# A message-passing network: GpSimd's transfers written out, four turns per pass of the edge network's loops, and a chain moved into four steps

## The chip, the cores and the metric

The kernel runs on one core of a Trainium2 chip. The metric is device time of one execution in microseconds (us). A core has five engines with their own instruction streams: TensorE (PE in the profile; its weight loads are PEld), VectorE (DVE), ScalarE (ACT), GpSimd (POOL) and SyncE (SP), which here only issues DMA transfers. They meet through semaphores alone.

## The reference

Four layers over a graph of 6250 nodes with 64 features and 200,000 edges sorted by destination; each layer ends with `x = layernorm(x + layer(x))`. Layer 0 sums messages `xw[etype, src]` of 16 relations by destination, layer 1 a mean of neighbours, layer 2 two graph convolutions. Layer 3 is the edge network:

```python
edge_input = concatenate([x[row], x[col], edge_attr, edge_weight / CUTOFF])   # 64 + 64 + 16 + 1
h = silu(edge_input @ ew1 + eb1)                                              # 128
m_ij = silu(h @ ew2 + eb2)
agg = segment_sum(m_ij, row, num_segments=6250)                               # by source
upd = silu(concatenate([x, agg]) @ nw1 + nb1) @ nw2 + nb2
```

All of it is float32.

## The kernel before

Edges are padded to 128 lanes of 1568, so an edge column is one edge on each of 128 partitions.

The first gather (`gather_pass` with l = 0) takes 28 chunks of 56 columns. GpSimd copies the chunk's indices (L583) and issues 56 indirect DMAs (L586), each fetching 128 rows of the relation table. VectorE scans each chunk into running sums (L613). Beside that VectorE, ScalarE and TensorE count matrices for the later layers (L788 to L866), and ScalarE fills the arrays `slots` and `q_starts` with zeros. `by_pairs` writes the first two chunks out and puts the others in a loop of two chunks a pass. GpSimd waits for the gathers and scans of the chunk before the last, as there are two buffers.

The edge network (`edge_mlp`) has 56 turns, c = 0 to 55. Edges come sorted by destination and are needed sorted by source, so each turn writes 28 columns, with all that an edge needs, into `slots` by indirect DMA (L1545, scatters by GpSimd), and reads groups of 4 tiles of 128 slots back in source order. Four turns after its start (LEAD) a turn c also handles 8 groups, one per step s = 0 to 7; the slots read in turn c need the scatters of chunk c - 1 landed. After the last turn 95 groups are left and run by a loop of 8 groups a pass.

In turn c the engines do this, each in its own order:

- SP waits for chain c, loads the q rows of chunk c + 2, waits for the scatters up to chunk c - 1, then loads slots (L1498, four buffers), one group a step.
- ScalarE casts the edge attributes of chunk c + 1 in steps 0, 2 and 4 (L1753; the first cast also waits until the scatters of chunk c - 1 have left its buffer), and has four evictions and activations in each step for the groups (L1762, L1768, L1780, L1774, the last one at the step's end).
- VectorE prepares chunk c + 1: the address block (`addresses`, L1561 to L1571), a chain of 28 links (`extend`, L1581, 128x128, each needing the one before), and two remainders (L1588) in steps 1 and 3, each needing a cast. For the groups it has lanes (L1593), one-hot rows (`hot`, L1599) of the group three steps back, and four additions (`add`, L1615) into `agg` of the group six steps back, at places that it loads into registers (`bins`) at every even step.
- TensorE runs, for each step, transposes (L1683), the combine of the group four steps back (L1729), layer 1 (L1690 to L1695), layer 2 (L1714, L1719) and the sources (L1706). Its combine of step s waits for VectorE's additions of step s, and VectorE's one-hot of step s for TensorE's combine of step s - 1. Its own loop has one turn a pass.
- GpSimd waits for all links and casts of chunk c (`wait_counts(pool, (links, ...), (part3, ...))`) and issues 28 scatters.

On VectorE the address block stands at the head of step 0, ahead of all else, and four links are interleaved with the four additions in each of steps 0 to 6. GpSimd's scatters are in `by_pairs`; SP, VectorE and ScalarE write turns 0 to 5, 54 and 55 out and loop over the others with two turns a pass, 24 passes.

Of the kernel before, what the change touches and what calls it, by code (L numbers as in the profile page):

```python
# [28 lines left out]
NCH = -(-E // (P * CH))  # L29
# [33 lines left out]
assert BT >= NT and WA * WB == BT * WT and NT % 4 == 1 and KT % (2 * WH) == 0  # L63
assert NCH % 2 == 0 and NCE % 2 == 0 and NH % 2 == 1
assert NBINS >= NT and UPTO[-1] == NCE and all(g * GR * P >= n * CE * P + NT * (P - 1) - P + 1 for n, g in zip(PART_TURNS, PART_GROUPS))
# [5 lines left out]
def gnn_kernel(nc, x, src, dst, etype, dst_t, attr_rows, rel_w, gcn_w, bias_rows, ew1, we, ew2, hid_b,  # L71
# [5 lines left out]
    with ctx, nc.allow_non_contiguous_dma(reason="columns of the edge lists"):  # L77
# [125 lines left out]
        def by_pairs(eng, n, body):  # L203

            for u in range(2):
                body(0, u, u, True)
            with eng.Fori(1, n // 2) as i:
                for u in range(2):
                    body(i, u, i * 2 + u, False)

        class Chain:
# [360 lines left out]
        def gather_pass(l, table, index, flag=None):  # L572
# [3 lines left out]
            with block:  # L576
                @block.gpsimd
                def _(pool):
                    def chunk(i, u, c, first):
                        if not first:  # L580
                            pool.wait_ge(gathered[u], (i + past) * (16 * CH))
                            pool.wait_ge(scanned[u], i + past)
                        nc.gpsimd.tensor_copy(get_rows[:, u, :], index[:, ds(c * CH, CH)]).then_inc(idx_ready[u], 1)  # L583
                        wait_counts(pool, (idx_ready[u], i + (past + 1)))
                        for k in range(CH):
                            nc.gpsimd.indirect_dma_start(G[u][:, k, :], None, table, rows(get_rows[:, u, k:k + 1]))\  # L586
                                .then_inc(gathered[u], 16)
                    only_if(pool, flag, lambda: by_pairs(pool, NCH, chunk))
                    if l == 0:
                        nc.gpsimd.iota(cross[:, :], pattern=[[1, NP]], base=0, channel_multiplier=0,  # L590
                                       allow_small_or_imprecise_dtypes=True).then_inc(counted, 1)
# [845 lines left out]
        def edge_mlp():  # L1437
# [48 lines left out]
            with block:  # L1486
                @block.sync
                def _(sp):
# [37 lines left out]
                    turn(LEAD // 2, 1, LEAD + 1, 1, False, True)  # L1526
                    with sp.Fori(LEAD // 2 + 1, NCE // 2 - 1) as i:
                        for u in range(2):
                            turn(i, u, i * 2 + u, i * 2 + (u - LEAD), False, True)
                    for u in range(2):  # L1530
# [9 lines left out]
                @block.gpsimd  # L1540
                def _(pool):
                    def chunk(i, u, c, first):
                        wait_counts(pool, (links, (c + 1) * LINKS), (part3, c + 1))
                        for k in range(CE):
                            nc.gpsimd.indirect_dma_start(slots, rows(put_at[:, u, k:k + 1]), RB[u][:, k, :], None)\  # L1545
                                .then_inc(put[u], 16)
                    by_pairs(pool, NCE, chunk)
                    for u in range(2):
                        pool.wait_ge(put[u], 16 * CE * (NCE // 2))

                @block.vector
                def _(dve):
# [64 lines left out]

                    CHAIN = CE // GR
                    ADD_LAG = 6

                    def block_slots(m, first, count=BLOCK, last=False, i=None, c=None, v=None):
# [3 lines left out]
                        def there(k):  # L1625
                            return m is not None and (k >= 0 or not first) and not (last and k >= REST)
                        at = ()
                        for s in range(count):
                            if c is not None and s == 0:
                                addresses(i, c, v)  # L1630
                            if c is not None and s in (1, 3):
# [4 lines left out]
                            if there(k) and k % 2 == 0:  # L1636
                                at = bins(m, k, 2 if there(k + 1) else 1)
                            for j in range(GR):
                                if c is not None and s < CHAIN:
                                    extend(i, c, v, s * GR + j)  # L1640
                                if there(k):
                                    add(m, k, first and k < 2, j, at[k % 2 * GR + j])
                                if j == 1 and there(s - 3):
                                    hot(m, s - 3, first and s - 3 < 2)
# [20 lines left out]
                    turn(LEAD // 2, 1, LEAD + 1, 1, False, True)  # L1665
                    with dve.Fori(LEAD // 2 + 1, NCE // 2 - 1) as i:
                        for u in range(2):
                            turn(i, u, i * 2 + u, i * 2 + (u - LEAD), False, True)
                    for u in range(2):
# [74 lines left out]
                def _(act):  # L1744
# [51 lines left out]
                    turn(LEAD // 2, 1, LEAD + 1, 1, False, True)  # L1796
                    with act.Fori(LEAD // 2 + 1, NCE // 2 - 1) as i:
                        for u in range(2):
                            turn(i, u, i * 2 + u, i * 2 + (u - LEAD), False, True)
                    for u in range(2):  # L1800
# [163 lines left out]
```

## Time and profile before

| | us |
|---|---|
| median of 3 runs | 6179.6 (6175.5 to 6185.0) |
| the profiled execution | 6185.8 |
| its span | 6184.1 |
| TensorE busy | 4007.3 (65%) |
| VectorE busy | 3990.5 (65%) |
| ScalarE busy | 2299.6 (37%) |
| GpSimd busy | 3334.4 (54%) |

The page's slices are 154.6 us each; slices 2 to 15 are the first gather, 23 to 37 the edge network with scatters, the last three what follows. A timeline row gives the start, the duration, the work, its output and input, how often, and in brackets the idle time of the engine ahead of it with what ended it; "issue" means that nothing which the profile shows was waited for. PEclk is the granted TensorE clock as a share of full speed.

### The profile page before, as it was taken

To read this page: it belongs to the slowest core of one execution; us is meant where nothing else is said; L and a number is where in the kernel's file an instruction comes from. 1 tells how busy PE (TensorE), PEld (TensorE's weight loads), DVE (VectorE), ACT (ScalarE), POOL (GpSimd) and SP (SyncE) were. 2 spreads that over 40 slices of the span, in tenths; PEclk is the share of its full clock that TensorE was granted. 3 is DMA by queue.
4 is the path that set the end of the run, shared out by engine and by line. 5 is a ranking of instruction groups with operands and counts; after the bars stand their busy time and mean duration, and the time that the engine had idled before them with its cause. 6 is when DMAs were issued, how large, how long until landed. Compare 5 with 4: busy or idle time off the path is not lost. (4 is left out here: it accounts for less than half of the span.)

```text
span 6184.1 us, 128246 instructions
## 1 busy us (share of the span) xinstructions
PE 4007.3 (65%) x33555; PEld 3027.3 (49%) x33556; DVE 3990.5 (65%) x13566; ACT 2299.6 (37%) x4845; POOL 3334.4 (54%) x3285
## 2 busy tenths in 40 slices
PE   6733333333333333396797219988898898889997
PEld 2411111111111112396797117777777777777886
DVE  1568888888888886687685335555555555555444
ACT  2144444443333332000001115555555555555554
POOL 0477777777777776100000577766767777667000
PEclk6556666666766666698897559999999999999998
DMA  6277666666666664487593346655655555555332
GB/s 231 76 263 240 224 224 224 225 224 227 227 227 227 227 227 143 182 335 296 236 376 114 131 151 193 197 184 190 197 192 195 195 190 190 189 195 172 94 89 70
DMA packets 547642, 1235.07 MB, mean 200 GB/s; under 512 B 203028, under 2 KB 243853, under 8 KB 510078
## 3 DMA queue, kind: packets, MB, share of 16 engines
q1 hardware_dynamic: 258268, 621.42, 30.0%
q10 hardware_dynamic: 160290, 406.74, 17.5%
q0 software_dynamic: 128608, 202.58, 10.5%
q14 instruction: 423, 3.47, 0.2%
q8 instruction: 53, 0.87, 0.1%
HBM read 617.24 MB, written 626.78 MB: 201 GB/s over the span
## 5 line engine op out<-in xcount | busy, mean ns | idle before, releaser
L1545 POOL DMA_INDIRECT slots<-wide_buf,key_flat x1568 | 1579.9, 1008 | 666.6 <-issue 609.3
L586 POOL DMA_INDIRECT wide_buf<-rel_table,get_rows x1568 | 1632.0, 1041 | 553.7 <-issue 532.5
L842 PE MATMUL PS<-xt 128*128 128x392 bf16 x2496 | 721.8, 410 | 1248.6 <-DVE xt L818 1214.4
L842 PEld LDWEIGHTS PS<-xt 128*128 128x128 bf16 x2496 | 202.4, 109 | 1677.1 <-DVE xt L818 1544.2
L818 DVE TENSOR_SCALAR xt<-lane,key_rel 128x392 bf16<-128x392 f16 x2496 | 815.1, 327 | 0.0
L1076 PE MATMUL PS<-xt,wide_buf 128*128 128x192 bf16 x7203 | 599.7, 247 | 192.9 <-DVE xt L1105 192.1
L1729 PE MATMUL PS<-xt 128*128 128x128 f32 x4024 | 615.6, 299 | 125.5 <-DVE cross L1615 124.6
L1076 PEld LDWEIGHTS PS<-xt,wide_buf 128*128 128x128 bf16 x7203 | 599.1, 142 | 193.6 <-DVE xt L1105 192.7
L866 ACT CAST node<-PS 128x392 bf16<-128x392 f32 x832 | 385.4, 480 | 723.8 <-PE PS L842 712.7
L1599 DVE TENSOR_TENSOR xt<-key_flat,xt 128x512 f32<-128x512 bf16 x503 | 346.9, 690 | 463.0 <-PE PS L1729 462.8
L1581 DVE SCALAR_TENSOR_TENSOR wide_buf<-wide_buf,same 128x128 f32<-128x128 f32 x1567 | 549.4, 351 | 145.8 <-issue 140.7
L1615 DVE TENSOR_TENSOR cross<-cross,PS 128x128 f32 x2012 | 566.0, 281 | 85.5 <-issue 37.5
L814 DVE TENSOR_SCALAR xt<-count_bf,key_flat 128x128 bf16<-128x128 bf16 x2496 | 607.4, 243 | 0.0
L1719 PE MATMUL PS<-ew_s,xt 128*128 128x128 f32 x4024 | 603.6, 295 | 0.0
L613 DVE TENSOR_TENSOR_SCAN wide_buf<-PS,wide_buf 128x56 f32<-128x56 f32 x1792 | 402.7, 311 | 297.7 <-DMA wide_buf<-rel_table,get_rows 297.7
L1729 PEld LDWEIGHTS PS<-xt 128*128 128x128 f32 x4024 | 522.5, 203 | 145.6 <-DVE cross L1615 139.2
L1780 ACT ACTIVATE xt<-PS 128x512 f32<-128x512 f32 x503 | 300.3, 597 | 743.5 <-PE PS L1719 743.5
L1719 PEld LDWEIGHTS PS<-ew_s,xt 128*128 128x128 f32 x4024 | 505.6, 197 | 119.2 <-issue 119.2
L1430 POOL DMA_INDIRECT q_starts<-wide_buf,start_row x49 | 59.7, 1219 | 917.0 <-ACT wide_buf L1342 902.4
L852 ACT ACTIVATE xt<-count_bf,node 128x128 bf16<-128x128 bf16 x1568 | 477.7, 389 | 21.6 <-ACT node L866 20.7
L1706 PE MATMUL PS<-bits,node 128*128 128x128 bf16 x6036 | 430.6, 222 | 0.0
L1768 ACT ACTIVATE bits<-PS 128x512 bf16<-128x512 f32 x503 | 301.6, 600 | 294.6 <-PE PS L1690 294.6
(269 smaller groups left out, 5349.8 us busy)
## 6 DMA issues: line engine op xcount, KB each, us to landing
wide_buf<-counts SPq DMA_DIRECT2D x147, 1568.0 KB, 8.6
slots<-zeros ACTq DMA_DIRECT2D x28, 6656.0 KB
xt<-slots SPq DMA_DIRECT2D x503, 364.0 KB
q_starts<-zeros ACTq DMA_DIRECT2D x28, 3584.0 KB
wide_buf<-q_starts SPq DMA_DIRECT2D x56, 1792.0 KB
counts<-node ACTq DMA_DIRECT2D x52, 1568.0 KB, 5.7
sums<-wide_buf SPq DMA_DIRECT2D x28, 1792.0 KB
rel_table<-wide_buf ACTq DMA_DIRECT2D x49, 512.0 KB, 2.6
```

Source lines behind the costliest of these rows:

```text
L586: nc.gpsimd.indirect_dma_start(G[u][:, k, :], None, table, rows(get_rows[:, u, k:k + 1]))\
L814: ins = nc.vector.tensor_scalar(place_hot[b][:, j, :], count_bf[:, :], key_slot[:, q, w, 2 * j + 1:2 * j + 2], None, ALU.is_equal)
L818: ins = nc.vector.tensor_scalar(key_hot[b][:, j, :], lane[:, :], key_rel[:, w, j:j + 1], None, ALU.is_equal)
L842: ins = nc.tensor.matmul(PS[b][:, 0:WC], place_hot[b][:, j, :], key_hot[b][:, j, :], start=j == 0, stop=j == WJ - 1)
L852: ins = nc.scalar.activation(hot[b][:, k * P:(k + 1) * P], count_bf[:, :], ACT.Sign, bias=place_off[:, ds(c * CH + (s * HB + k), 1)])
L1076: ins = nc.tensor.matmul(PS[s % 4][:, 0:PARTS * F], bufs[s % 4].rearrange("p (d s) -> p s d", s=NT)[:, k, :], parts[:, k, :, :].rearrange( ...
L1545: nc.gpsimd.indirect_dma_start(slots, rows(put_at[:, u, k:k + 1]), RB[u][:, k, :], None)\
L1581: nc.vector.scalar_tensor_tensor(out=RB[v][:, k, 0:H], in0=above, scalar=same[:, ds(c * CE + k, 1)], in1=QD[v][:, k, :], op0=ALU.mult, op1 ...
L1615: nc.vector.tensor_tensor(agg[:, ds(at, P)], agg[:, ds(at, P)], AP[k % 2][:, tile_cols(j)], ALU.add)\
L1706: ins = nc.tensor.matmul(ZP[k % 2][:, tile_cols(j)], P3[:, ds(at[j] + a * NP, P)], OT[k % 2][:, tile_cols(j)], start=False, stop=j == GR - ...
L1719: ins = nc.tensor.matmul(Z2[k % 2][:, tile_cols(j)], h1[k % 2][:, tile_cols(j)], ew2_s[:, :], start=False, stop=j == GR - 1)
L1729: ins = nc.tensor.matmul(AP[k % 2][:, tile_cols(j)], hot_rows[k % 2][:, tile_cols(j)], msg[k % 2][:, tile_cols(j)], start=True, stop=True)
```

## The change

`straight` writes all chunks out in a row. GpSimd uses it in the first gather and for all scatters; `by_pairs` stays for the other engines in the gather, and for GpSimd in the later gathers, which don't run for these inputs. The edge network's loops of SP, VectorE and ScalarE take four turns a pass, 12 passes; TensorE's loop is as before. On VectorE the address block moves from the head of step 0 to step 1, behind its remainder, lanes and bins; the chain now has eight links in each of steps 1 to 3 (two per addition) and four in step 4. All instructions of the computation are the same ones.

```diff
+        def straight(n, body):
+
+            for c in range(n):
+                body(c // 2, c % 2, c, c < 2)
...
-                    only_if(pool, flag, lambda: by_pairs(pool, NCH, chunk))
+                    if l == 0:
+                        straight(NCH, chunk)
+                    else:
+                        only_if(pool, flag, lambda: by_pairs(pool, NCH, chunk))
...
-                    with sp.Fori(LEAD // 2 + 1, NCE // 2 - 1) as i:
-                        for u in range(2):
-                            turn(i, u, i * 2 + u, i * 2 + (u - LEAD), False, True)
+                    with sp.Fori(0, (NCE // 2 - LEAD // 2 - 2) // 2) as q:
+                        for u in range(4):
+                            turn(q * 2 + (LEAD // 2 + 1 + u // 2), u % 2, q * 4 + (LEAD + 2 + u), q * 4 + (2 + u), False, True)
...
-                    by_pairs(pool, NCE, chunk)
+                    straight(NCE, chunk)
...
                         for s in range(count):
-                            if c is not None and s == 0:
-                                addresses(i, c, v)
                             if c is not None and s in (1, 3):
                                 remainder(c, v, s // 2)
...
                                 at = bins(m, k, 2 if there(k + 1) else 1)
+                            if c is not None and s == 1:
+                                addresses(i, c, v)
                             for j in range(GR):
-                                if c is not None and s < CHAIN:
-                                    extend(i, c, v, s * GR + j)
+                                if c is not None and 1 <= s < 1 + CE // (2 * GR):
+                                    extend(i, c, v, (s - 1) * 2 * GR + 2 * j)
                                 if there(k):
                                     add(m, k, first and k < 2, j, at[k % 2 * GR + j])
+                                if c is not None and 1 <= s < 1 + CE // (2 * GR):
+                                    extend(i, c, v, (s - 1) * 2 * GR + 2 * j + 1)
+                                elif c is not None and s == 1 + CE // (2 * GR):
+                                    extend(i, c, v, (s - 1) * 2 * GR + j)
                                 if j == 1 and there(s - 3):
                                     hot(m, s - 3, first and s - 3 < 2)
```

The loops of VectorE and ScalarE change as SP's.

## Rows read from the trace of the kernel before

**Rows 1.** Stretches: us; PE, PEld, DVE, ACT, POOL busy; clock, DMA share, GB/s.
```profile
3741.00:5700.00 1959.00, 1764.68 (x15319) 1479.54 (x15319) 1145.33 (x4121) 1049.78 (x1718) 1383.87 (x1375) 0.94 0.59 191
5740.00:6100.00 360.00, 359.61 (x3320) 305.36 (x3321) 157.24 (x513) 199.78 (x340) 0.00 (x0) 0.99 0.30 89
```

**Rows 2.** Waits, 389 to 2400 us: engine, line, releaser, total us, times, longest.
```profile
POOL wide_buf L586 <- issue: 496.2, 1421, 5.3
DVE wide_buf L613 <- DMA wide_buf<-rel_table,get_rows: 290.3, 25, 12.6
```

**Rows 3.** Timeline of GpSimd, first gather: start us, duration, work, idle before it.
```profile
388.78 0.97 POOL L586 DMA_INDIRECT wide_buf<-rel_table,get_rows  x1 [0.75 <-POOL get_rows L583]
395.02 0.95 POOL L586 DMA_INDIRECT wide_buf<-rel_table,get_rows  x1 [5.26 <-issue]
...
2263.44 0.94 POOL L586 DMA_INDIRECT wide_buf<-rel_table,get_rows  x1 [5.14 <-issue]
```

**Rows 4.** Groups of instructions, 3741 to 5700 us: the scatters.
```profile
L1545 POOL DMA_INDIRECT slots<-wide_buf,key_flat x1375 | 1385.0, 1007 | 575.4 <-issue 549.3 <-DVE wide_buf L1581 25.0 <-ACT wide_buf L1753 1.2
```

**Rows 5.** Waits, 3741 to 5700 us.
```profile
DVE xt L1599 <- PE PS L1729: 281.4, 213, 4.4
...
PE PS L1729 <- DVE cross L1615: 124.1, 97, 4.8
```

**Rows 6.** Timeline of TensorE: turn 6, a quiet turn, turn 55.
```profile
3750.44 0.42 PE L1683 MATMUL PS<-key_flat,xt 128*108 128x128 bf16 x4 [3.28 <-DMA xt<-slots]
...
4585.98 0.39 PE L1683 MATMUL PS<-key_flat,xt 128*108 128x128 bf16 x4
...
4591.50 1.16 PE L1729 MATMUL PS<-xt 128*128 128x128 f32 x8 [0.94 <-DVE cross L1615]
...
4595.45 0.39 PE L1683 MATMUL PS<-key_flat,xt 128*108 128x128 bf16 x4
...
5703.23 0.39 PE L1683 MATMUL PS<-key_flat,xt 128*108 128x128 bf16 x4
```

**Rows 7.** Timeline of ScalarE and VectorE in that quiet turn, steps 0 to 2.
```profile
4586.77 1.40 ACT L1753 CAST wide_buf<-zeros 128x1428 bf16<-128x1428 f32 x1
4588.20 0.66 DVE L1588 TENSOR_TENSOR zeros<-zeros,wide_buf 128x476 f32<-128x476 f32 x1 [2.90 <-ACT wide_buf L1753]
...
4592.53 0.35 DVE L1581 SCALAR_TENSOR_TENSOR wide_buf<-wide_buf,same 128x128 f32<-128x128 f32 x1 [0.86 <-issue]
```

**Rows 8.** Timeline of VectorE: links without a loop; the address block's two ends.
```profile
3564.05 6.19 DVE L1581 SCALAR_TENSOR_TENSOR wide_buf<-wide_buf,same 128x128 f32<-128x128 f32 x16
...
4580.37 0.28 DVE L1561 TENSOR_SCALAR key_flat<-row_idx 128x28 int32 x1
...
4581.64 0.27 DVE L1593 COPY xt<-xt 128x4 f32<-128x4 f32 x1
```

**Rows 9.** Timeline around an end of VectorE's loop.
```profile
4545.07 0.18 DVE L1561 TENSOR_SCALAR key_flat<-row_idx 128x28 int32 x1 [5.45 <-issue]
4545.97 1.39 ACT L1753 CAST wide_buf<-zeros 128x1428 bf16<-128x1428 f32 x1
...
4550.32 2.06 PE L1729 MATMUL PS<-xt 128*128 128x128 f32 x8 [4.75 <-DVE cross L1615]
...
4555.91 0.39 PE L1683 MATMUL PS<-key_flat,xt 128*108 128x128 bf16 x4
```

**Rows 10.** Timeline of TensorE around turn 28's start.
```profile
4623.49 0.42 PE L1683 MATMUL PS<-key_flat,xt 128*108 128x128 bf16 x4 [2.07 <-DMA xt<-slots]
4626.31 2.07 PE L1729 MATMUL PS<-xt 128*128 128x128 f32 x8 [2.39 <-DVE cross L1615]
...
4633.70 0.64 PE L1683 MATMUL PS<-key_flat,xt 128*108 128x128 bf16 x4
...
4638.78 0.39 PE L1683 MATMUL PS<-key_flat,xt 128*108 128x128 bf16 x4
```

**Rows 11.** DMA queue of the instructions, 3741 to 5700 us: packets, MB, share.
```profile
q14 instruction: 146, 1.20, 0.2%
```

More of the change, by code:

```diff
@@ L63 @@
 assert BT >= NT and WA * WB == BT * WT and NT % 4 == 1 and KT % (2 * WH) == 0
-assert NCH % 2 == 0 and NCE % 2 == 0 and NH % 2 == 1
+assert (NCE // 2 - LEAD // 2) % 2 == 0 and NCH % 2 == 0 and NCE % 2 == 0 and NH % 2 == 1
 assert NBINS >= NT and UPTO[-1] == NCE and all(g * GR * P >= n * CE * P + NT * (P - 1) - P + 1 for n, g in zip(PART_TURNS, PART_GROUPS))
@@ L1616, in add @@
                             .then_inc(added, 1)
-                    CHAIN = CE // GR
+                    assert CE % (2 * GR) == GR
                     ADD_LAG = 6
@@ L1665, in _ @@
                     turn(LEAD // 2, 1, LEAD + 1, 1, False, True)
-                    with dve.Fori(LEAD // 2 + 1, NCE // 2 - 1) as i:
-                        for u in range(2):
-                            turn(i, u, i * 2 + u, i * 2 + (u - LEAD), False, True)
+                    with dve.Fori(0, (NCE // 2 - LEAD // 2 - 2) // 2) as q:
+                        for u in range(4):
+                            turn(q * 2 + (LEAD // 2 + 1 + u // 2), u % 2, q * 4 + (LEAD + 2 + u), q * 4 + (2 + u), False, True)
                     for u in range(2):
@@ L1796, in _ @@
                     turn(LEAD // 2, 1, LEAD + 1, 1, False, True)
-                    with act.Fori(LEAD // 2 + 1, NCE // 2 - 1) as i:
-                        for u in range(2):
-                            turn(i, u, i * 2 + u, i * 2 + (u - LEAD), False, True)
+                    with act.Fori(0, (NCE // 2 - LEAD // 2 - 2) // 2) as q:
+                        for u in range(4):
+                            turn(q * 2 + (LEAD // 2 + 1 + u // 2), u % 2, q * 4 + (LEAD + 2 + u), q * 4 + (2 + u), False, True)
                     for u in range(2):
```

## The prediction

> **What bounds the kernel now.** I read the stretches first [rows 1]. In the part of the edge network in which edges are scattered TensorE is busy 1764.7 of 1959 us at a granted clock of 0.94; behind the last scatter it is busy 359.6 of 360. The first gather is another matter.
>
> There GpSimd waits for nobody: the idle time ahead of its gathers is put down to issue, while VectorE waits 290 us for gathered rows [rows 2]. The timeline shows what the issue time is [rows 3]: 0.30 us between any two gathers, and once per pass of the loop 5.1 to 5.3 us, one gather after the pass began. There are 13 such gaps from 395.0 to 2263.4. The first two chunks, written out already, have none. So GpSimd bounds this stretch.
>
> In the edge network it takes more care. One scatter takes 1.007 us plus 0.30, so a chunk of 28 takes 36.6 us [rows 4]. TensorE needs 39 matmuls per group, and in the last stretch of [rows 1] it runs 3320 of them in 360 us, which is 4.2 us a group and 33.6 a turn of 8. But from the start of turn 6 to that of turn 55 pass 1952.8 us, 39.9 a turn [rows 6]. Neither is the bound alone: GpSimd waits 25 us for VectorE's chain [rows 4], VectorE 281 us for TensorE, and TensorE 124 for VectorE's additions [rows 5]. I take one quiet turn apart, because the change rearranges exactly this.
>
> **A step with four links, as it is.** Step 0 of turn 27 starts on TensorE at 4585.98 (transposes of L1683). ScalarE's first cast follows its last activation of the step before, 4586.77 to 4588.17, and only then VectorE may run the remainder that opens its step 1, at 4588.20 [rows 6, 7]. TensorE's combine (L1729) of step 1 starts at 4591.50, having waited 0.94 for VectorE's last addition. So VectorE's part took 3.3 us: 0.66 the remainder, 2.6 four links and four additions with the one-hot among them. So the order is: step 0 + 2.2 us, VectorE's work, combine. After that combine the next step starts 3.95 later [rows 6].
>
> **A step with eight links, as it will be.** Three prices are needed.
> - The address block, from its first instruction to the next one behind it, is 4580.37 to 4581.64, 1.27 us [rows 8]. It moves from step 0 to behind the remainder of step 1.
> - One link behind another: 16 in 6.19 us, 0.387 each, in code without a loop [rows 8]. A link followed by an addition takes 0.50 together in the loop, 2.6 less some 0.6 for the one-hot, over four pairs. So link, addition, link is 0.50 + 0.39 = 0.89. Inside the loop a link behind a link can't be dearer than the 0.50 of a pair by much; below it can't be under 0.27, the start of an addition behind a link. I take 0.40.
> - Register loads for the bins ahead of even steps, 0.86 [rows 7]. They are there already.
>
> Step 1, counted from the remainder's start R: 0.66 + 1.27, then 4 x 0.90 plus 0.6 for the one-hot, less the eighth link that TensorE doesn't need (about 0.4): the last addition ends at R + 5.7 instead of R + 3.3. With R = step 0 + 2.2 the combine starts 8.0 after step 0, instead of 5.5. Without any wait it would be 4.5. So step 1 costs 3.5 us over the floor (now about 1). Step 2: 0.3 to the end of the eighth link, 0.86 and again 3.8: combine behind combine 4.9, which is 0.7 over 4.2. Step 3 has the second remainder, which waits for a cast in ScalarE's step 2: 1.1 over the floor. Step 4 has four links and no remainder and stays below 4.2; steps 5 to 7 and 0 have none. A quiet turn is then 33.6 + 3.5 + 0.7 + 1.1 = 38.9 us. This is longer than GpSimd's 36.6, so the scatters wait for the chain, and the chain is done three steps earlier without anybody using it. The slots of a turn are there before TensorE wants them.
>
> **TensorE's clock.** Each such turn has one idle stretch of TensorE of about 3.4 us ahead of the combine of step 1. In the rows, a wait of 4.75 us is followed by a combine of 2.06 us where 1.16 is normal, half speed (1.2 for 2.4 GHz), and the next step starts 5.6 behind it instead of 3.95: 1.6 lost [rows 9]. A pair of waits, 2.07 and 2.39 with 0.4 us of work between them, loses 3.4 in its own step (4626.31 to 4633.70, less 3.95) and 0.9 in the next: 4.3 [rows 10]. A wait of 0.94 loses nothing [rows 6]. For 3.4 us I take 2.9, between 1.6 and 4.3. The slowed step is longer than VectorE's 4.9, so the 0.7 of step 2 is absorbed in it, and step 3 pays that 0.7 back, as its remainder comes from a cast behind the slow step: 41.8 us.
>
> **The ends of VectorE's loop.** Now one every second turn: 5.45 us before its address block, and TensorE waits 4.75 for the additions [rows 9]. With four turns a pass there are 12 ends. In the new order step 0 has neither addresses nor links, so VectorE is done 2.8 us after step 0 began, and TensorE waits 2.4; the rest of the gap lies under the cast for which step 1 waits anyway. The combine of step 1 then starts 8.6 after step 0 without and 9.9 with a slowed clock, 5.4 over the floor, and with 1.8 for step 3 the turn is 33.6 + 5.4 + 1.8 = 40.8. So (3 x 41.8 + 40.8) / 4 = 41.5 a turn.
>
> **The loops of SP and ScalarE.** Where SP's loads come late, they wait for landed scatters or the chain, and with turns above 36.6 they come early: nothing. ScalarE shows no gap at an end of its loop: where VectorE has its 5.45 us, ScalarE's cast starts without idle time ahead of it, at 4545.97 [rows 9]. I count nothing, and keep the gap of VectorE's loop as the upper bound for a body twice as long (rival 3).
>
> **GpSimd written out, edge network.** Its loop gaps and SP's wait for scatters leave the path, but what is late next is VectorE's step 1. They are part of the 39.9 that is replaced. Early turns are an exception: until TensorE has fallen behind, three turns run at the scatters' pace, some 37 us.
>
> **The sum**, against the profiled execution of 6185.8 us (span 6184.1).
> - First gather: 13 gaps of 5.15 less the ordinary 0.30: 63. VectorE has 290 us of waiting over 25 chunks there, 11.6 each, of which 2.4 go, so it doesn't take over.
> - Turns 6 to 54: 3 x 37 + 46 x 41.5 = 2020, against 1952.8: + 67.
> - Turns 4 and 5, where TensorE waits for scatters: one loop gap, - 2.
> 6185.8 - 63 + 67 - 2 = 6188. The median of the runs is 6.2 below the profiled one, so 6182. What the gather gives back, the crowded steps take.
>
> **Rivals.**
> 1. The clock doesn't fall for a single wait of 3.4 us. Rows for it: a wait of 0.94 costs nothing, and no row has a lone wait between that and 4.75. Against: the pair with 4.5 us lost more than the lone 4.75. Turns are 38.9 (39.5 with a loop end), mean 39.05: 111 + 46 x 39.05 = 1907, - 46; with - 65 the time is 6069. If it falls in half of the turns, about 6125.
> 2. The intended case: the eight links find room in VectorE's waits for TensorE (281 us, 5.7 a turn), and the turn is GpSimd's 36.6 to 36.9. Then - 145 - 65: 5970. Against it stands the order of R: the waits lie ahead of the one-hots of steps 5 to 0, not in step 1, which starts only when the cast is through.
> 3. Slower: ScalarE's loop, with a body of four turns, gets a gap at its end as VectorE's has. It stands ahead of the first cast, so R moves from + 2.2 to + 7.5, the combine of step 1 to 13.3, against 9.9 (turn with a loop end and slowed clock). 3.4 to 4.6 each, 12 ends, 41 to 55: 6230. It decides from the point where ScalarE's wait is longer than the 2.4 us that TensorE waits for VectorE in the same step. For it: VectorE's gap is there [rows 9] and ScalarE's body doubles. Against: in the edge stretch the instruction queue moved 1.20 MB over some 24 passes, 49 KB each [rows 11], so only some engines fetch their bodies anew, and ScalarE waits nowhere for it.
> The Trainium skill ("Runtime: NRT & Kernel Launch", Instruction fetch mechanics) says that instructions are prefetched in sequence in blocks, and that a taken branch to a block outside the two held ones must fetch it first. By that rule, VectorE's and GpSimd's gaps agree with the trace, and ScalarE's longer body can come to lie over a third block, which would give rival 3's 6230.
> 4. The written-out gathers get such gaps too, as nothing is looped but everything fetched: no gain in the first gather, 6245. Against: 112 written-out gathers have none [rows 3], and the chunk behind them starts after an ordinary 0.75.
>
> Other bounds: link behind link at 0.50 instead of 0.40 adds 0.4 a step to three steps, 1.2 a turn, + 55; at 0.27 - 70.
>
> **How the numbers follow.** My forecast, no change within some 35 us (own range 6145 to 6220): 0.48. Rival 1 in full or in part 0.20, rival 2 0.07, rival 3 0.15, rival 4 0.04, dearer links or something unseen 0.06. A measurement of this kernel tells 0.2% (12 us) from no change. Of my own case about 0.17 lies below 6170, 0.15 within, 0.16 above. Faster 0.17 + 0.20 + 0.07 = 0.44; same 0.17 with a remainder of the others; slower 0.39. The range 6065 to 6245 leaves out rival 2 and a little at both ends.
>
> **What would show it.** In the profile after: GpSimd's issue time ahead of L586 falls by about 63 us, and all that follows starts that much earlier. In the edge network TensorE's wait for VectorE's additions rises from 124 to 170 us or more, with one row of about 3.4 us per turn in step 1, followed by matmuls at half speed; the mean granted clock of the stretch falls below 0.94; scatters wait some 4 us a turn for the chain or the casts. A turn near 37 us proves rival 2, near 39 rival 1; idle time of 5 us on ScalarE ahead of L1753 every fourth turn proves rival 3. I am wrong from the start if the remainder of step 1 isn't held by the cast.

## The result, and the profile after

The changed kernel takes 6264.2 us (median of 4 runs, 6254.2 to 6268.6) against 6177.5 for the kernel before (4 runs): ratio 1.014, 95% interval 1.0128 to 1.0152. It is slower by 1.4%, 82 us above the forecast of 6182 and 19 above the end of its range. The profiled execution took 6254.2 us, its span is 6252.4.

Two dates split the difference of 68.3 us between the spans. Turn 6 starts at 3751.3 (before 3750.4), turn 55 at 5777.9 (before 5703.2). So the first part gains nothing, where the forecast had 65 us; turns 6 to 54 take 2026.6 us instead of 1952.8, where the forecast had 2020; what follows is 6 us shorter.

The fences below show lines picked out of a view; other lines between them are left out, also where no "..." stands.

The stretches of the profile after, columns as in [rows 1]:

```profile
3741.00:5700.00 1959.00, 1709.29 (x14758) 1430.89 (x14757) 1159.69 (x3958) 1008.90 (x1657) 1346.75 (x1330) 0.94 0.55 186
```

In the same 1959 us TensorE does 14,758 matmuls instead of 15,319, at the same granted clock of 0.94. Its idle time has grown from 194.3 to 249.7 us. Per turn that is 5.3 us in place of 4.0, so of the 1.5 us by which a turn is longer, 1.3 are waiting.

The first gather, waits of GpSimd from 389 to 2400 us, answering to [rows 2]:

```profile
POOL wide_buf L591 <- issue: 495.5, 1418, 5.3
```

and in the timeline two of the gaps, answering to [rows 3]:

```profile
394.37 0.95 POOL L591 DMA_INDIRECT wide_buf<-rel_table,get_rows  x1 [5.31 <-issue]
...
2267.39 0.94 POOL L591 DMA_INDIRECT wide_buf<-rel_table,get_rows  x1 [5.21 <-issue]
```

The transfers are written out, and nothing changed: 495.5 us for 496.2, a gap ahead of the same gathers, number 113 counted from 0 and every 112th after it, 13 in all.

Waits in the edge network, 3741 to 5700 us, answering to [rows 4, 5], behind them one line of the kernel before that the rows lack:

```profile
PE PS L1741 <- DVE cross L1623: 246.3, 105, 3.6
PE PS L1695 <- DMA xt<-slots: 3.4, 3, 2.4
DVE xt L1607 <- PE PS L1741: 265.9, 180, 3.9
DVE zeros L1596 <- ACT wide_buf L1765: 230.7, 84, 3.9
DVE xt L1601 <- issue: 67.1, 11, 6.5
POOL slots L1553 <- ACT wide_buf L1765: 197.2, 46, 8.3
```

```profile
PE PS L1683 <- DMA xt<-slots: 70.1, 28, 4.3
```

TensorE's wait for VectorE's additions has doubled, from 124.1 to 246.3 us. It hardly waits for slots any more, 3.4 us where it was 70.1. GpSimd now waits for the last cast, 4.3 us in most turns: it is no longer what sets the pace. The ends of VectorE's loop are the 11 waits at L1601, 6.1 us each; before, 20 waits of 5.3 to 6.2 us at L1561 were put down to issue.

A quiet turn (27, from 4613.91) and the loop's end ahead of it, from the timelines of TensorE, ScalarE and VectorE, answering to [rows 6, 7, 9]:

```profile
4570.89 0.17 DVE L1601 COPY xt<-xt 128x4 f32<-128x4 f32 x1 [6.43 <-issue]
4573.94 1.16 PE L1741 MATMUL PS<-xt 128*128 128x128 f32 x8 [3.54 <-DVE cross L1623]
4580.41 0.63 PE L1695 MATMUL PS<-key_flat,xt 128*108 128x128 bf16 x4
...
4613.91 0.39 PE L1695 MATMUL PS<-key_flat,xt 128*108 128x128 bf16 x4
4614.70 1.40 ACT L1765 CAST wide_buf<-zeros 128x1428 bf16<-128x1428 f32 x1
4616.13 0.66 DVE L1596 TENSOR_TENSOR zeros<-zeros,wide_buf 128x476 f32<-128x476 f32 x1 [3.65 <-ACT wide_buf L1765]
4618.11 0.39 PE L1695 MATMUL PS<-key_flat,xt 128*108 128x128 bf16 x4
4622.10 1.48 PE L1741 MATMUL PS<-xt 128*128 128x128 f32 x8 [3.60 <-DVE cross L1623]
4628.89 0.63 PE L1695 MATMUL PS<-key_flat,xt 128*108 128x128 bf16 x4
4633.36 0.39 PE L1695 MATMUL PS<-key_flat,xt 128*108 128x128 bf16 x4
4635.38 1.16 PE L1741 MATMUL PS<-xt 128*128 128x128 f32 x8 [1.64 <-DVE cross L1623]
```

VectorE can open step 1 only when the cast is through, at step 0 + 2.2 us; 5.9 us of its work follow; TensorE's combine starts 8.2 after step 0, having waited 3.60. The clock falls during it (1.48 us where 1.16 is normal), and from these transposes to the next 10.8 us pass. This is the forecast's picture (R = step 0 + 2.2, combine at 8.0, wait 3.4).

### The profile page after: what moved, and what is told of

It is laid out like the page before. It is cut to its first block and busy times, and to the rows that moved or that the text cites. A ratio compares the mean times of both kernels' runs of the same rounds, so it can differ in the third digit from the quotient of the medians.

```text
span 6252.4 us, 127962 instructions
## 1 busy us (share of the span) xinstructions
PE 4012.6 (64%) x33555; PEld 3031.2 (48%) x33556; DVE 4051.6 (65%) x13566; ACT 2296.0 (37%) x4845; POOL 3344.5 (53%) x3285
## 5 line engine op out<-in xcount | busy, mean ns | idle before, releaser
L1084 PE MATMUL PS<-xt,wide_buf 128*128 128x192 bf16 x7203 | 600.3, 247 | 192.6 <-DVE xt L1113 192.0
L1084 PEld LDWEIGHTS PS<-xt,wide_buf 128*128 128x128 bf16 x7203 | 599.6, 142 | 193.3 <-DVE xt L1113 192.6
```

The costliest lines, as they stand in the source:

```text
L1084: ins = nc.tensor.matmul(PS[s % 4][:, 0:PARTS * F], bufs[s % 4].rearrange("p (d s) -> p s d", s=NT)[:, k, :], parts[:, k, :, :].rearrange( ...
```

## The experiments

Ratios are to the kernel before on the same chip; one of 1.002 is 12 us. "Mean turn" is from the start of turn 6 to that of turn 55 over 49, in the timeline: 39.9 us before, 41.4 in the changed kernel.

### The parts alone: e1 to e4

**e1: only the written-out transfers** (gather and scatters, everything else as before).

```diff
-                    by_pairs(pool, NCE, chunk)
+                    straight(NCE, chunk)
```

> Only GpSimd's two streams are written out, loops and chain as before. Theory (the 5 us gap belongs to every 112th transfer of GpSimd, whether looped or not, since the changed kernel has it at transfers 113, 225, ... too): no change, 6177 +- 10 us, 13 gaps of 5.1 to 5.3 us in the first gather as before. Rival (a gap belongs to the loop's end in the edge network at least, and the changed kernel hides its removal): the scatters lose 7 us every fourth turn, up to 12 x 5 = 60 us faster.

Measured: 6177.2 us, ratio 1.0004 (0.9995 to 1.0013), mean turn 39.5. The gap of the first pass is there at its old place:

```profile
396.03 0.95 POOL L591 DMA_INDIRECT wide_buf<-rel_table,get_rows  x1 [5.18 <-issue]
```

All 13 gaps of the pass are there, of 5.1 to 5.2 us. The time is the theory's, and the scatters' gaps stay too (6.4 to 7.2 us from the third on). So the forecast's term of - 63 us is refuted with nothing else changed.

**e2: only the loops of four turns** on SyncE, VectorE and ScalarE.

> Only the loops of SP, VectorE and ScalarE take four turns, chain as before. Theory: 12 of 24 ends of VectorE's loop go, each worth 3 to 5.5 us: 36 to 66 us faster, about 6130 us. Rival (the longer body costs ScalarE a gap at its end): faster by less than 20 us or slower, with idle time of 5 us on ScalarE ahead of its first cast.

Measured: 6168.5 us, ratio 0.9995 (0.9986 to 1.0004), mean turn 39.4. The expectation of a gain missed; the time is the rival's, without the rival's sign, as ScalarE shows no idle time at its loop's end. VectorE's waits in 3741 to 5700 us tell why, e2 first and the kernel before second:

```profile
DVE key_flat L1561 <- DMA slots<-wide_buf,key_flat: 121.2, 26, 6.5
DVE key_flat L1561 <- issue: 65.6, 11, 6.8
```

```profile
DVE key_flat L1561 <- DMA slots<-wide_buf,key_flat: 81.5, 16, 6.3
DVE key_flat L1561 <- issue: 111.1, 20, 6.2
```

Before, the loop's end took 111.1 us of these and the landed scatters 81.5. Half the ends are gone, and the same instruction, the head of the address block, waits for the scatters instead, 186.8 us in all where it was 192.6. This points to GpSimd as what sets the pace there: its 36.6 us a turn, with one gap of 7 us in every fourth, didn't change.

**e3: only the moved chain**, loops of two turns.

> Only the address block and the chain are moved, loops of two turns, GpSimd's loops as before. Theory (the crowded steps 1 to 3 alone make the kernel slower): turns of 41.3 us, about 6250 us, as the changed kernel or up to 15 us more for its 12 further loop ends. Rival (the loss comes from the loops or from GpSimd's stream): 6180 us.

Measured: 6220.5 us, ratio 1.0073 (1.0053 to 1.0093), mean turn 40.6, between the theory and the rival. This is the only part that costs by itself. Its timeline has the lone wait of 3.6 us in two kinds (TensorE, step 1 and the step behind it, of turns 27 and 29):

```profile
4605.20 1.16 PE L1732 MATMUL PS<-xt 128*128 128x128 f32 x8 [3.61 <-DVE cross L1615]
4609.15 0.39 PE L1686 MATMUL PS<-key_flat,xt 128*108 128x128 bf16 x4
...
4683.62 2.07 PE L1732 MATMUL PS<-xt 128*128 128x128 f32 x8 [3.60 <-DVE cross L1615]
4691.02 0.63 PE L1686 MATMUL PS<-key_flat,xt 128*108 128x128 bf16 x4
```

The same wait of 3.6 us is followed by a step at full speed in the first turn (next step 3.95 us later, turn 39.2) and by one at half speed in the other (7.4 later, turn 42.7). So rival 1 and the forecast were both half right: the clock falls behind it in some turns and not in others.

**e4: written-out transfers and loops of four turns, the chain as before.**

> The changed kernel without the moved chain. Theory: as the kernel with four-turn loops alone, about 6130 us. Rival (only together do they help or harm): differs from that one by more than 12 us.

Measured: 6173.1 us, ratio 0.9999 (0.9988 to 1.0011). Nothing again: the same as e2, as expected, but at 6173 and not at 6130. So the moved chain costs 0.7% with loops of two turns and 1.4% with the rest of the change, though the rest is worth nothing alone. That is an interaction, and e8 looks for it.

### What in step 1 costs: e5 to e7, e12

**e5: TensorE's idle time filled in part.** The changed kernel; one more loop around the transposes of step 1:

```diff
-                        for j in range(GR):
-                            ins = nc.tensor.transpose(TP[0:K, tile_cols(j)], SRH[k % 4][:, j, 2 * H:2 * H + K], ident_bf)
+                        for _ in range(8 if k == 1 else 1):
+                            for j in range(GR):
+                                ins = nc.tensor.transpose(TP[0:K, tile_cols(j)], SRH[k % 4][:, j, 2 * H:2 * H + K], ident_bf)
```

> The changed kernel, with the four transposes of a turn's step 1 issued eight times, so that TensorE does about 28 x 0.097 = 2.7 us of useless work in the 3.5 to 3.6 us in which it waits for VectorE's adds there. Theory (a third to a half of the loss is TensorE's clock, which falls to its lower level behind this wait): the steps behind it run at 4.2 us instead of 5.2 to 7, most turns come to 39.2 to 39.6 us, the mean to about 39.7 instead of 41.4, and the time to 6264 - 1.7 x 49 = about 6180 (6160 to 6210). Rival (the loss is VectorE's late work, whatever the clock does): the useless work moves nothing or costs, 6255 to 6290, and the turns stay at 41 us.

Measured: 6258.5 us, ratio 1.0143 (1.0122 to 1.0165). The 32 transposes took 1.95 us, less than planned, and 2.0 us of idle time were left in front of the combine, with a slowed combine behind it (turn 28, step 1):

```profile
4700.62 1.81 PE L1742 MATMUL PS<-xt 128*128 128x128 f32 x8 [2.04 <-DVE cross L1623]
```

By its time this is the rival. But the idle time was only partly filled, so it doesn't decide, and e12 took more.

**e12: the same with 17 times.**

> The changed kernel, the four transposes of a turn's step 1 issued 17 times. At the 1.95 us that 32 of them took when issued eight times, 68 take about 3.8 us and cover the whole lone wait of 3.6 us (with 32, 2.0 us of it were left and the half-speed matmuls behind it stayed). Theory (idle time in front of it makes the clock fall): the matmuls behind it run at full speed, turns of 39.2 to 40 us, 6180 to 6215. Rival (the clock falls for another reason than this wait): half-speed steps remain, 6250 to 6290.

Measured: 6282.7 us, ratio 1.0172 (1.0155 to 1.0189). Turn 28 in TensorE's timeline, steps 1 and 2:

```profile
4664.56 3.96 PE L1696 MATMUL PS<-key_flat,xt 128*108 128x128 bf16 x68
4668.52 1.16 PE L1742 MATMUL PS<-xt 128*128 128x128 f32 x8
4672.46 0.39 PE L1696 MATMUL PS<-key_flat,xt 128*108 128x128 bf16 x4
```

With no idle time ahead of it the combine runs at full speed, and turns like this one take 39.2 to 39.3 us, where those of the changed kernel take 39.2 to 42.7, mostly 40.8 to 42.2. So in most quiet turns the clock is worth 1.6 to 3 us. But the time missed its expectation and lies in the rival's range: turns with a loop's end take 45 to 50 us (there the wait is in step 0, and the useless work comes on top; only the last takes 38.7), so the mean turn is 41.0; and each turn behind the last scatter takes 37.0 instead of 33.5, which in some 12 turns is 41 us. So in these turns the idle time is what makes the clock fall, but useless work isn't a way to keep it up.

**e6: links spread again.** The address block in step 1, the links four to a step in steps 1 to 7.

> The loops as in the changed kernel and the address block in step 1, but the 28 links stay four to a step, in steps 1 to 7. VectorE's step 1 loses four links (4 x 0.35 to 0.50 = 1.4 to 2.0 us), so the lone wait of TensorE shrinks from 3.6 to 1.6 to 2.2 us. Theory (the crowding of step 1 is what costs): turns of 39.4 to 40.0 us, 6175 to 6205 us. Rival (it is the address block's place alone): turns of 41 us, 6245 to 6270.

Measured: 6256.9 us, ratio 1.0132 (1.0111 to 1.0153). By its time the rival, but by its waits neither theory (3741 to 5700 us):

```profile
PE PS L1691 <- DMA xt<-slots: 205.8, 47, 7.0
PE PS L1737 <- DVE cross L1623: 27.3, 47, 0.6
```

The lone wait is gone (27.3 us in all, none over 0.6). In its place TensorE waits for slots at nearly every turn's start, since the chain ends a step later than before the change, GpSimd's scatters start later and land late. The profile puts GpSimd's waits at the start of most of its chunks, mostly 3.3 to 7.7 us, down to issue; at chunks 22 to 24 the first scatter starts 0.8 us after the last link ended. The chain must not be in the way in step 1, and must be done before step 7.

**e7: the address block back at the head of step 0**, links eight to a step in steps 1 to 3.

> The changed kernel with the address block back at the head of step 0, its links still eight to a step in steps 1 to 4. VectorE's step 1 loses the address block (1.4 us with its gaps), the lone wait comes to about 2 us. Theory (step 1 was too full, by block and links together; either of them out of it is enough): turns of 39.4 to 40.2 us, 6175 to 6215. Rival (eight links to a step cost as such): turns of 41 us or more, 6245 to 6275.

Measured: 6193.1 us, ratio 1.0030 (1.0015 to 1.0044), in the theory's range. Quiet turns are mostly 37.9 and 39.4 us, but those with a loop's end 43 to 46. Taking 1.3 us out of step 1 gives back most of the loss: step 1 was too full.

### The loops, with the moved chain: e8

**e8: the changed kernel with a two-turn loop on VectorE alone.**

> The changed kernel, VectorE's loop of the edge network alone back to two turns; SyncE's and ScalarE's keep four. Chain moved with two-turn loops everywhere was 6220, the changed kernel 6264. Theory (VectorE's longer end of a four-turn loop, 5.6 to 6.4 us against 4.3 to 5.0, leaves TensorE waiting 3.5 instead of 1.8 us there and its clock falls; nothing is won since the chain's move, not the loop's end, sets those turns): 6215 to 6230 with 24 loop ends of 4.3 to 5.0 us in VectorE's rows. Rival (the turns' phase against GpSimd's, set by all loops together): 6250 to 6270.

Measured: 6208.6 us, ratio 1.0057 (1.0037 to 1.0076): the theory, a little under its range. One loop's end, VectorE's and TensorE's timelines:

```profile
4554.24 0.17 DVE L1601 COPY xt<-xt 128x4 f32<-128x4 f32 x1 [4.78 <-issue]
4557.30 1.16 PE L1740 MATMUL PS<-xt 128*128 128x128 f32 x8 [1.89 <-DVE cross L1623]
4563.17 1.16 PE L1740 MATMUL PS<-xt 128*128 128x128 f32 x8 [1.54 <-DVE cross L1623]
4567.11 0.39 PE L1694 MATMUL PS<-key_flat,xt 128*108 128x128 bf16 x4
```

A gap of 4.8 us splits the turn's wait in two, 1.89 in step 0 and 1.54 in step 1, and the clock stays: 39.2 us. In the four-turn loop the gap here is 6.4 (11 of them, 5.6 to 6.5), the wait ahead of step 0's combine 3.54, half speed follows (rows at 4573.94 and 4580.41 above), and that turn takes 43.9. So four-turn loops halve the number of VectorE's gaps and make each 1.3 us longer, past what TensorE's reserve at a turn's start covers; and they replace turns of 39.2 us by quiet turns, of which most are slowed.

### What the gap of 5 us is counted in: e9, e10, e13

The trace of the kernel before had the answer to the loop theory, in its edge network: there a pass of GpSimd's loop has 56 scatters, yet the long gaps of its timeline are 112 scatters apart.

```profile
3822.97 0.97 POOL L1545 DMA_INDIRECT slots<-wide_buf,key_flat  x1 [7.31 <-issue]
...
3979.94 0.97 POOL L1545 DMA_INDIRECT slots<-wide_buf,key_flat  x1 [7.17 <-issue]
```

**e9: each gather as two of 64 partitions.**

```diff
...
-                            nc.gpsimd.indirect_dma_start(G[u][:, k, :], None, table, rows(get_rows[:, u, k:k + 1]))\
-                                .then_inc(gathered[u], 16)
+                            for h in range(2):
+                                nc.gpsimd.indirect_dma_start(G[u][64 * h:64 * h + 64, k, :], None, table, rows(get_rows[0:64, u, k:k + 1]))\
+                                    .then_inc(gathered[u], 16)
...
```

> The kernel before, each gather of GpSimd's first pass written as two of 64 partitions, both with the row numbers of the first 64 (so the upper half of the gathered rows is not the reference's; the number of rows is the same). It tells what GpSimd's gap of 5.1 to 5.3 us is counted in. If in transfers: a gap at transfers 113, 225, 337, ..., that is after every 56 pairs, 27 or 28 gaps in the pass. If in rows or in what a transfer puts into its queue: a gap every 200 to 224 transfers, 13 to 15 gaps. If it were the end of the loop's pass (two chunks, now 224 transfers): also every 224, at the loop's end alone.

**e10: four more waits ahead of each gather.**

```diff
+                            for _ in range(4 if l == 0 else 0):
+                                pool.wait_ge(begun, 1)
```

> The kernel before with four more waits, always fulfilled, ahead of every gather of GpSimd's first pass. If the gap of 5 us comes with so many instructions fetched by GpSimd, it comes earlier than after 112 transfers (at about every 20 to 60, or with the loop's longer body in a changed place). If it is counted in transfers: still at 113, 225, ... and 13 of them, with 1 us or less between transfers otherwise.

**e13: each gather as one of 96 partitions and one of 32.**

> The kernel before, each gather of GpSimd's first pass written as one of 96 partitions and one of 32, by the row numbers of the first 96 and the first 32 (the last 32 partitions' rows are not the reference's). With two transfers of 64 there was no gap over 0.9 us in 2941 transfers. If the gap belongs to transfers of more than 64 rows, it comes after every 112 of the larger ones (every 224 transfers), 13 times, or at another regular distance. If splitting as such removes it, because GpSimd then issues fewer rows in a microsecond: no gap again.

Measured: e9 7977.7 us, e10 6172.0, e13 7986.0, in one run each. A transfer of 64 rows takes GpSimd nearly as long as one of 128 (0.96 us on average), so the doubled number explains the time: 3136 times 0.96 + 0.30 us against 1568 times 1.04 + 0.30 with 13 gaps is about 1790 us more. In e10 the gaps stand where they stood:

```profile
549.03 0.94 POOL L588 DMA_INDIRECT wide_buf<-rel_table,get_rows  x1 [5.25 <-issue]
...
704.90 0.94 POOL L588 DMA_INDIRECT wide_buf<-rel_table,get_rows  x1 [5.13 <-issue]
```

112 gathers lie between the two, with 448 more waits in the code than before; the trace has 226 instructions at their line. In e9 (389 to 4100 us) the longest wait put down to issue is 0.3 us:

```profile
POOL wide_buf L587 <- issue: 886.8, 2908, 0.3
```

and in e13 it is the same, 884.5 us in 2902 waits, the longest 0.3. For e9 none of the three expectations came true, as the gap went away, and e13 went the way of its second: no gap again. So it doesn't come with the loop (e1), nor with the instructions fetched (e10), nor with the number of transfers as such (e9, e13). In the gather it comes after every 112 transfers of 128 rows. What brings it wasn't found, as e9 and e13 changed two things: a transfer has fewer rows, and, as the expectation of e13 says, GpSimd issues fewer rows in a microsecond.

The scatters show that it is not one fixed stop. Their gaps are 112 apart in every run, but the first is always 1.9 us, and the later ones are 6.8 to 7.3 us before the change, 2.2 to 3.0 in the changed kernel and 2.2 to 3.4 in e18 below, where this one stands at the place of the 7.17 above:

```profile
3970.34 0.97 POOL L1545 DMA_INDIRECT slots<-wide_buf,key_flat  x1 [3.19 <-issue]
```

The Trainium skill ("DMA: Bandwidth & Descriptors", The descriptor swizzle) says that one transfer of 1 MiB to 128 partitions, issued from GpSimd, puts eight data descriptors and one for completion on each side into every engine's queue. By that page, as an estimate, 112 transfers would be 112 x 9 = 1008 descriptors an engine. No run here shows a queue's length or how full it is, so a full queue stays a thought.

### A version that beats both: e11, e14 to e18

**e11: the links one step later**, eight in each of steps 2 to 4 and four in step 5, the address block in step 1.

```diff
-                                if c is not None and 1 <= s < 1 + CE // (2 * GR):
-                                    extend(i, c, v, (s - 1) * 2 * GR + 2 * j)
+                                mine = () if c is None else range((s - 2) * 8 + j * 8 // GR, (s - 2) * 8 + (j + 1) * 8 // GR)
+                                mine = [q for q in mine if s >= 2 and q < CE]
+                                for q in mine[:(len(mine) + 1) // 2]:
+                                    extend(i, c, v, q)
                                 if there(k):
                                     add(m, k, first and k < 2, j, at[k % 2 * GR + j])
...
+                                for q in mine[(len(mine) + 1) // 2:]:
+                                    extend(i, c, v, q)
```

> The changed kernel with its address block in step 1 as it is, and the 28 links one step later: eight in each of steps 2 to 4 and four in step 5. The first links of a turn then don't stand behind ScalarE's first cast (for which VectorE waits 230.7 us in all in the changed kernel) in the same step as the address block. Theory (TensorE's lone wait of 3.6 us in step 1 is the cast's late arrival plus 5.9 us of VectorE's work behind it; eight links of that are 8 x 0.45 = 3.6 us): the wait goes, step 1 takes 4.2 to 4.7 us in place of 7.9 to 10.8, turns are 37 to 38 us but for what GpSimd's transfers need (about 38.4 with their gap), and the time is 6110 to 6165. Rival (the later chain holds GpSimd's scatters back, which then hold back the loads of the slots, as when the links ran in steps 1 to 7): waits of TensorE for the slots of over 100 us and 6180 to 6260.

Measured: 6130.6 us, ratio 0.9910 (0.9894 to 0.9927), in the theory's range. Quiet turns mostly take 37.9 us, turns with a loop's end 42.2 on average, and TensorE waits 3.6 us for slots.

**e14: e11 with VectorE's loop of two turns.**

> As e11 (links in steps 2 to 5), but VectorE's loop with two turns. Theory (with TensorE's lone wait gone, a loop's end shows again, 4.3 to 5.0 us each, partly covered by the room in step 1; 24 of them against 12 of 5.6 to 6.7): 6135 to 6165, some 5 to 30 us over e11's 6131. Rival (four-turn loops cost here as in the changed kernel): 6080 to 6120, faster than e11.

Measured: 6098.9 us, ratio 0.9874 (0.9857 to 0.9891). The rival: four-turn loops cost here too, 0.36%. The theory had compared the sums of the gaps, 24 shorter ones against 12 longer ones. In the traces TensorE waits 144.1 us for the additions and 39.5 for slots, against 197.8 and 3.6 in e11, and from 3741 to 5600 us 2 of 392 combines of eight matmuls take over 1.4 us, against 21 of 377.

**e15: e11 with six links a step** in steps 2 to 6.

> As e11, but six links to a step in steps 2 to 6 (the last has four). Theory (a step with eight links and four adds takes VectorE 4.7 to 5.9 us, more than TensorE's 4.2; six fit): TensorE's waits for the adds fall from 197.8 us to under 120, 6100 to 6130. Rival (the later end of the chain holds GpSimd back: its waits for the links, 60.7 us in e11, grow past 100 us): 6135 to 6180.

Measured: 6124.0 us, ratio 0.9917 (0.9900 to 0.9933), in the theory's range. The wait for the additions fell to 59.3 us as expected, but that for the slots rose from 3.6 to 113.7, with no gain over e11. It isn't the rival: GpSimd waits 6.7 us for the links, not over 100. As an estimate, it is at its own pace: 36.9 us for 28 scatters and a quarter of a gap of 6.8 us are 38.6, and the mean turn is 38.7.

**e16: e11 with loops of six turns.**

> As e11, with loops of six turns in place of four: 8 ends in place of 12. In e11 a turn with a loop's end took 40 to 44 us, the others 38.0: each end 2 to 6 us. Theory: 4 ends fewer by 4 to 5 us, 6105 to 6125. Rival (the gap grows with the loop's length, 4.3 to 5.0 us with two turns and 5.6 to 6.7 with four, so that nothing is won): 6125 to 6150.

Measured: 6129.7 us, ratio 0.9930 (0.9911 to 0.9946), in the rival's range. Nothing won over e11: of the eight turns with an end seven take 40.7 to 44.1 us.

**e17: e14 again, and e18: the kernel before with the moved chain alone, in e11's steps.**

> The kernel of e14 once more: 6099 us in four runs, 1.26% under before. If that stands: 6090 to 6110, ratio 0.985 to 0.990.

> The kernel before, with the address block in step 1, its 28 links eight to a step in steps 2 to 4 and four in step 5, all loops of two turns and GpSimd's transfers in their loops. Theory (the written-out transfers and the four-turn loops of SyncE and ScalarE move nothing, as e1, e2 and e8 beside e3 say): 6090 to 6115, within 0.2% of e17. Rival (the four-turn loops of the other two engines carry part of the gain): 6120 to 6150.

Measured: e17 6102.3 us, ratio 0.9886 (0.9871 to 0.9900); e18 6105.8 us, ratio 0.9889 (0.9874 to 0.9904). Both lie in their ranges. The gain is confirmed, and all of it is the place of the address block and the chain: nothing else of the change is needed. e18 is 1.1% faster than before, and e3, whose links stand one step earlier, 0.7% slower. In e14 and e17, with mean turns of 38.0 and 38.1 us, GpSimd is close to its own pace: 36.7 us for 28 scatters and a quarter of a gap of 5.8 or 6.2 us are 38.2 or 38.3 as an estimate.

Turn 31 of e18, TensorE in steps 1 to 4:

```profile
4706.12 0.39 PE L1686 MATMUL PS<-key_flat,xt 128*108 128x128 bf16 x4
4708.06 1.16 PE L1732 MATMUL PS<-xt 128*128 128x128 f32 x8 [1.55 <-DVE cross L1615]
...
4712.72 1.16 PE L1732 MATMUL PS<-xt 128*128 128x128 f32 x8 [0.33 <-DVE cross L1615]
...
4718.51 1.16 PE L1732 MATMUL PS<-xt 128*128 128x128 f32 x8 [1.47 <-DVE cross L1615]
...
4723.35 1.16 PE L1732 MATMUL PS<-xt 128*128 128x128 f32 x8 [0.50 <-DVE cross L1615]
```

Its waits in 3741 to 5610 us:

```profile
PE PS L1732 <- DVE cross L1615: 183.0, 183, 2.4
PE PS L1686 <- DMA xt<-slots: 5.3, 3, 2.3
POOL slots L1545 <- DVE wide_buf L1581: 21.9, 24, 4.6
```

And its stretch 3741 to 5600 us:

```profile
3741.00:5600.00 1859.00, 1668.86 (x15097) 1395.08 (x15096) 1194.84 (x4062) 1037.61 (x1694) 1378.97 (x1360) 0.99 0.61 200
```

TensorE still waits, 188 us in all, about as much as before the change (194, over a slightly longer stretch). But it waits in portions of 0.3 to 2.4 us, and the granted clock is 0.99 instead of 0.94: from 3741 to 5600 us 8 of 387 combines of eight matmuls take over 1.4 us, while it is 44 of 371 before and 40 of 358 in the changed kernel. A matmul takes 110.5 ns of TensorE's busy time in place of 115.2, which over the 15,097 of this stretch is 70 us, nearly the whole gain of 71. What pays is not less waiting but waiting in pieces that leave the clock up.

## Why the prediction was wrong, point by point

- **First gather, - 63 us: the step that failed.** The gap stands at every 112th transfer, looped or not (e1), and isn't the loop's end: nothing was gained where 63 us were counted. This is rival 4's outcome, 6245 as the forecast priced it, and it got a chance of 0.04; rival 4's reason, that everything is fetched, is not borne out either, as the gap doesn't move when more is fetched (e10). Its "against", that the 112 written-out gathers have no gap, was the evidence itself misread: 112 is the distance, and the first gap comes one gather behind them, where the loop happened to begin. A look at the scatters, whose loop has 56 a pass and whose gaps are 112 apart, would have told the two apart.
- **Turns 6 to 54, 2020 us: 2026.6 measured.** The difference of 7 is one term: three early turns at 37 us each, 111 in all, took 118.9. The other 46 were forecast at 41.5 each, 1909, and took 1907.7.
- **Step 1: right in its mechanism and nearly in size.** The cast holds the remainder at step 0 + 2.2 (2.2 measured); the combine at + 8.0 (8.2); a lone wait of 3.4 us (3.5 to 3.6). Rival 2, room in VectorE's waits, fell with it.
- **The clock, 2.9 us for each such wait: right as a mean only.** Of the 34 quiet turns 5 took about 39.2 us, with no fall, and the others mostly 40.8 or 42.1, with one: 41.2 on average (39.2 to 42.7) for the 41.8 forecast. Both prices occur, as e3 shows with one and the same wait. "The granted clock falls below 0.94" didn't come: before the change slowed steps were as frequent, so against the kernel before the turns lost mostly by waiting and hardly by the clock.
- **A turn with a loop's end, 40.8: too low.** It took 42.2 on average (38.5 to 45.0). The term for the wait in step 0 was 2.4 us, with a gap of 5.45; the gap is 6.1 in the four-turn loop, the wait 3.5, and the clock falls there as well. By e8 this end is worth 0.8% of the time. The two errors, 20 us too much in the quiet turns and 17 too little in these, all but cancelled, which was luck.
- **ScalarE's loop (rival 3): no gap appeared.** No idle time is noted ahead of L1765 in the whole stretch. VectorE's own gap grew instead, which the forecast had not.
- **The fetch rule.** The forecast counted GpSimd's gaps among those that agree with the rule of the Trainium skill ("Runtime: NRT & Kernel Launch", Instruction fetch mechanics) that a taken branch out of the two held blocks waits for a fetch. e1 has no branch there and the same gaps, so the trace doesn't agree for GpSimd; VectorE's gaps, which halve in number when the passes do, still do.
- **The balance.** With + 1 instead of - 65 ahead of turn 6, and + 74 instead of + 67 behind it, the forecast's 6188 for the profiled execution becomes 6261; 6 us came back behind turn 55.

## What to carry to other kernels

Before a regular gap is put down to a loop, count what lies between two gaps in a second place where the loop's body has another size. When work is moved between steps, place it behind what the step waits for in such a way that no step holds both the late start and the extra work: one step later turned a loss of 1.4% into a gain of 0.9% with the loops of four turns (e11), and one of 0.7% into a gain of 1.1% with those of two (e3, e18). And judge waits of TensorE by their length and what runs behind them, not by their sum.

## What the runs showed of the hardware

- GpSimd stops for 5.0 to 5.3 us after every 112 gathers of 128 rows (once 4.2 us, in e11, and once 2.2, in e16), with or without a loop, with or without 448 more waits in between. The scatters stop at the same distance, for 1.9 us the first time and then for 6.8 to 7.3 us before the change, 2.2 to 3.4 in the changed kernel and e18; what sets the length wasn't found. The DMA engines' busy share is no answer, 0.67 in the gather and 0.59 in the scatters before the change. With transfers of 64 rows, or of 96 and 32, over 2900 transfers passed with no wait over 0.3 us but those of up to 0.8 us for the copies of the indices.
- An indirect transfer of 64 rows takes GpSimd 0.96 us on average, one of 128 rows 1.04: halving them nearly doubles the time of a pass (the whole kernel took some 1800 us longer in e9 and e13).
- TensorE's clock behind a wait of 3.6 us is the full or the half one, by turns, in one and the same loop (e3). With waits of up to 1.9 us, two or three in neighbouring steps, it stayed at the full one in e8's and e18's turns shown; in e5's, a wait of 2.04 us behind 1.95 us of transposes was followed by a slowed combine.
- The end of VectorE's loop costs 4.8 us on average (4.1 to 5.3) with two turns a pass and 6.1 (5.6 to 6.5) with four, in otherwise the same kernel (e8 and the changed kernel). With the address block at the head of the turn it is 5.6 on average before the change and 6.5 in e2.
